# Test-time-training epilogue: one compact variance tile, spread by products, and a norm interleaved with the output product

## The chip, the cores and the metric

One Trainium2 chip, one core. The metric is the device time of one execution in microseconds (us); lower is better. The program is a stack of eight layers with one barrier between each two; the change lies in the fifth, the test-time-training layer `ttt2`.

## The reference, cut to what matters

`x` has 2 sequences of 1024 tokens of 256 values. The fifth layer adds to it (32 heads of 8 values):

```python
def _ln(x, gamma, beta):
    mu = x.mean(-1, keepdims=True)
    var = x.var(-1, keepdims=True)
    return gamma * ((x - mu) / jnp.sqrt(var + EPS)) + beta
...
    out = xq + _ln(Z1_bar, ln_w, ln_b)        # by head, 8 values
...
out = ys.transpose(1, 0, 3, 2, 4).reshape(Bb, Ll, HS)
out = _ln(out, post_norm_weight, post_norm_bias)   # by token, 256 values
return out @ o_w.T
```

`Z1_bar` comes from a scan over 64 mini-batches of 16 tokens. The change touches what follows the scan: the norm by head, the addition of `xq`, the norm by token, the output product and the residual. The scan keeps its head means at zero, so the variance by head is the mean of eight squares.

## The kernel before

All 2048 tokens are worked on at once. Features lie on partitions: `zT` (the memory of `xn`) holds the scan's result as 2 chunks of 128 features (`c`) by 2048 tokens, `z2` (the memory of `xnT`) its squares, `qT` the queries. Tokens are cut into 4 chunks of 512 (`ch`), or 16 tiles of 128 (`t`). Every engine runs its own list of instructions in order and waits on semaphores.

The layer begins with 30 loads on SP's queue; `w_in` counts them, and VectorE (L2233 on) starts its first weight products when all have landed. Then come the norm, the projections, and the scan: 64 steps, each a chain of some 25 VectorE instructions with TensorE products between them. GpSimd (POOL) does one thing in the scan, `k_tok` (L1985): two products of 128x256 by step, some two steps ahead.

The epilogue, in the order of its chain:

1. ScalarE squares `zT` into `z2` (L2216, 8 pieces of 128x512). TensorE multiplies each piece by `same_head` (L2139): the result is the variance by head, already spread over all 128 partitions, a PSUM bank for each. ScalarE takes the root into `rstdT` (L2221).
2. VectorE, chunk after chunk, in four steps of two pieces: reciprocal (L2422), `zT` times it (L2424), times `gamma` plus `beta` (L2426), plus `qT` (L2428). A step waits for the whole step before it.
3. TensorE sums over the 256 features with `ones` (L2146: the mean by token, spread over all partitions); VectorE subtracts it (`centre`, L2410), one chunk behind step 2; ScalarE squares into `z2` (L2226).
4. When all is centred, 16 tiles: TensorE multiplies by `w_post` (L2157) and sums the squares (L2160), in four PSUM banks; ScalarE takes the root (L2230), VectorE the reciprocal (L2439), and adds the scaled product to `x` (L2441).

Ahead of step 2 VectorE copies the row `v_row` out of PSUM (L2401) and adds it to all of `x` (L2403, one instruction).

## Time and profile before

| what | value |
|---|---|
| runs | 2376.75 us median of 3 (2375.14 to 2376.85) |
| the profiled execution | 2376.08 us, of which its span is 2374.4 us |
| busy share of the span | PE 74%, DVE 61%, ACT 37%, POOL 29% |
| mean granted TensorE clock | 0.816 of full speed |
| epilogue of the layer | from 1763.0 us (the scan's last output) to 1842.7 us (the last residual) |

PE is TensorE's matmul side, PEld its weight loads, DVE is VectorE, ACT ScalarE, POOL GpSimd, SP the engine that issues DMAs. Times of rows are microseconds from the start of the span. An instruction's row has its start, its length, engine, line, operation, and tiles as out<-in; "xN" after it says that N of them in a row were merged into one line, and a bracket at the end how long the engine was idle before and who ended that. Each f32 product stands as two matmuls (two passes). [...]

### The profile page before, as it was taken

Reading aid. Unit: us, or ns where it says so; the run is one execution under the profiler, and the core shown is the slowest. Engines: PE = TensorE matmul, PEld = TensorE weight load, DVE = VectorE, ACT = ScalarE, POOL = GpSimd, SP = SyncE. Lnnn points to the kernel's source line nnn. Section 1 sums busy time; section 2 is a strip of 40 time slices with the busy share of each in tenths; the row PEclk is TensorE's granted clock in tenths of the full one; section 3 lists DMA queues with packets and bytes.
Section 4 is the critical chain, followed back from the end, with each engine's and each line's share of the span. In section 5 each row is a group of like instructions: output and inputs, shape, how many; then the busy total and the mean of one; then the engine's idle time right before and its main releaser. Section 6 shows DMA issues by size and latency. Waiting matters only on the chain. (4 is left out here: it accounts for less than half of the span.)

```text
span 2374.4 us, 40450 instructions
## 1 busy us (share of the span) xinstructions
PE 1753.4 (74%) x14921; PEld 1226.5 (52%) x14921; DVE 1451.3 (61%) x3650; ACT 883.0 (37%) x1998; POOL 688.8 (29%) x801
## 2 busy tenths in 40 slices
PE   4599999987998336664397878888875497856662
PEld 2344444565776125654165657777764264535442
DVE  4476677341223569999786268888887864462222
ACT  2145655421222143333442145555541471442220
POOL 4211111014002426664631012222210401036884
PEclk9789999978999669998698865555556797867997
DMA  3611020072422112221001710000000100066856
GB/s 104 153 15 35 22 55 2 1 244 93 134 63 70 43 47 77 75 71 54 0 2 31 132 20 2 2 2 2 2 2 0 38 1 25 8 198 156 179 95 157
DMA packets 113247, 143.10 MB, mean 60 GB/s; under 512 B 36663, under 2 KB 93532, under 8 KB 112924
## 3 DMA queue, kind: packets, MB, share of 16 engines
q1 hardware_dynamic: 95516, 111.13, 16.8%
q0 software_dynamic: 15360, 27.28, 5.7%
q8 instruction: 122, 2.00, 0.4%
q10 hardware_dynamic: 2176, 2.10, 0.3%
q14 instruction: 73, 0.60, 0.1%
HBM read 97.42 MB, written 43.02 MB: 59 GB/s over the span
## 5 line engine op out<-in xcount | busy, mean ns | idle before, releaser
L577 DVE TENSOR_REDUCE a_negmax<-ps 128x1 f32<-128x512 f32 (+3 forms) x384 | 207.5, 556 | 82.7 <-PE ps L408 37.7
L543 ACT ACTIVATE a_prob<-ps 128x1024 f32<-128x1024 f32 (+1 forms) x192 | 155.4, 811 | 109.5 <-PE ps L438 71.2
L1228 POOL TENSOR_TENSOR s_drive<-s_size,s_b_wide 128x1024 f32<-128x1024 f32 x64 | 150.7, 2356 | 138.2 <-DVE s_h L1383 70.8
L1985 POOL TENSOR_TENSOR t_k_tok<-t_packed,t_head_w 128x256 f32<-128x256 f32 x128 | 77.4, 626 | 385.2 <-PE ps L2071 339.5
L1283 PE MATMUL ps<-ident,s_part 128*128 128x128 f32 x1024 | 130.3, 281 | 64.8 <-DVE s_part L1391 64.8
L1283 PEld LDWEIGHTS ps<-ident,s_part 128*128 128x128 f32 x1024 | 124.3, 195 | 75.4 <-DVE s_part L1391 70.7
L1383 DVE TENSOR_TENSOR_SCAN s_h<-ps,s_drive 128x1024 f32<-128x1024 f32 x64 | 146.6, 2290 | 2.6 <-POOL s_drive L1228 2.6
L2187 ACT ACTIVATE t_k_wide<-t_kT,t_row_head 128x64 f32<-128x64 f32 x512 | 127.9, 331 | 28.7 <-DVE t_qT L2303 28.7
L97 PE MATMUL ps<-ident,xn 128*128 128x128 f32 x224 | 45.6, 368 | 120.5 <-DVE xn L84 118.8
L405 PE MATMUL ps<-a_k_stack,a_q_stack 96*128 96x512 bf16 (+3 forms) x384 | 131.1, 345 | 4.6 <-DVE a_negmax L577 2.8
L1332 ACT ACTIVATE ps<-s_dt,s_a_neg 128x1024 f32<-128x1024 f32 x64 | 71.6, 1118 | 165.8 <-DVE s_h L1383 156.8
L1061 DVE TENSOR_TENSOR m_h<-m_silu,ps 128x341 f32<-128x341 f32 x55 | 28.3, 514 | 141.9 <-ACT m_silu L943 141.9
L3303 DVE TENSOR_TENSOR m_hT<-m_silu,ps 96x128 f32<-96x128 f32 x64 | 18.1, 283 | 151.9 <-ACT m_silu L3230 151.9
L1511 PE MATMUL ps<-f_xpart,f_w1T 128*128 128x512 bf16 x384 | 93.2, 398 | 20.1 <-DVE f_w2T L2532 11.4
L3111 POOL DMA_INDIRECT acc_rows<-m_ye,m_row_i x64 | 100.7, 1574 | 23.8 <-issue 17.4
L1523 PE MATMUL ps<-f_w2T,f_hpart 128*128 128x256 bf16 x768 | 92.5, 281 | 20.3 <-DVE f_hpart L1494 20.3
L434 PE MATMUL ps<-a_q_stack,a_k_stack 99*128 99x512 bf16 (+3 forms) x384 | 104.0, 332 | 0.8 <-ACT a_q_stack L530 0.7
L97 PEld LDWEIGHTS ps<-ident,xn 128*128 128x128 f32 x224 | 34.8, 190 | 131.2 <-DVE xn L84 125.9
L451 PE MATMUL ps<-a_prob,a_v 128*17 128x256 f32 (+3 forms) x1536 | 100.0, 333 | 2.8 <-DVE a_o L586 2.3
L2071 PE MATMUL ps<-t_g,t_k_tok 128*64 128x8 f32 x1024 | 65.8, 255 | 48.4 <-DVE t_g L2385 48.4
L878 PE MATMUL ps<-m_w,m_xeT 128*128 x312 | 96.8, 452 | 0.0
L1523 PEld LDWEIGHTS ps<-f_w2T,f_hpart 128*128 128x128 bf16 x768 | 76.3, 101 | 36.2 <-DVE f_hpart L1494 22.7
(471 smaller groups left out, 4357.7 us busy)
## 6 DMA issues: line engine op xcount, KB each, us to landing
s_b_wide<-s_b_rows SPq DMA_DIRECT2D x32, 512.0 KB, 3.7
m_w_gu<-L_ffn_gate_up SPq DMA_DIRECT2D x64, 192.0 KB, 3.5
a_parts<-a_part SPq DMA_DIRECT2D x48, 128.0 KB, 2.0
a_q_stack<-a_parts SPq DMA_DIRECT2D x96, 64.0 KB, 2.8
a_k_stack<-a_parts SPq DMA_DIRECT2D x96, 64.0 KB, 2.9
m_w_d<-L_ffn_down SPq DMA_DIRECT2D x64, 96.0 KB, 3.8
m_w<-L_ffn_w13T SPq DMA_DIRECT2D x2, 2728.0 KB
m_xe_rows<-m_zeros SPq DMA_DIRECT2D x13, 384.0 KB, 6.1
```

Source lines behind the costliest of these rows:

```text
L405: mm = pe.matmul(ps[:, bank, 0:w], q_stack[0:SROWS, g % 2, j, b * S + qt * P:b * S + (qt + 1) * P], k_stack[0:SROWS, g % 2, j, b * S + h * ...
L434: mm = pe.matmul(ps[:, bank, q0:CH], k_stack[0:MROWS.stop, g % 2, j, b * S + kb * P:b * S + (kb + 1) * P], q_stack[0:MROWS.stop, g % 2, j, ...
L451: mm = pe.matmul(ps[32 * j:32 * j + VROW, O_BANK, at], v[:, b * TPB + kb, g * QUAD + j, :], prob[:, every % 2, j, at], start=kb + e == 0, ...
L543: act.activation(prob[:, s % 2, i % 2 * 2:i % 2 * 2 + 2, q0:CH], ps[:, bank:bank + 2, q0:CH], ACT.Exp).then_inc(exp_ready, 1)
L577: dve.tensor_reduce(negmax[:, g % 2, r, h, i:i + 1], ps[:, PIECE_BANK + every % 2, 0:w], AX.X, ALU.max, negate=True).then_inc(max_ready, 1)
L878: mm = pe.matmul(ps[:, GU_BANK + 2 * (u % 2) + v, 0:HID], tokens[c], w13[:, whose, c, v * HID:(v + 1) * HID].rearrange("p a n -> p (a n)") ...
L1228: pool.tensor_tensor(drive[:, s % 2, :], dtx[:, c, span(i)], b_wide[:, i % WIDE, :], ALU.mult).then_inc(drive_ready, 1)
L1283: mm = pe.matmul(y_at(t, s % DC), part[:, s % 2, t * P:(t + 1) * P], ident[:, :], start=False, stop=s % PER_B >= PER_B - DC, skip_group_ch ...
L1383: dve.tensor_tensor_scan(h[:, s % 2, :], wide(DECAY_BANK), drive[:, s % 2, :], 0.0, ALU.mult, ALU.add).then_inc(h_ready, 1)
L1523: mm = pe.matmul(f.ps[:, DOWN_BANK + d % 2, 0:D], f.hpart[:, b, ch % 2, m, t * P:(t + 1) * P], f.w2T[:, m, :], start=m == 0 and b == 0, st ...
L2187: act.activation(k_wide[:, m % 2, :, h, :].rearrange("p (b c) t -> p b c t", b=B), k_in, ACT.Copy, scale=con["row_head"][:, h:h + 1]).then ...
L3111: pool.indirect_dma_start(out=acc_rows[a][:, :], out_offset=bass.IndirectOffsetOnAxis(row_i[:, j:j + 1], 0), in_=ye[:, j % YR, :], in_offs ...
```

## The change

- The constants get two tables, `head_cols` (128x64) and `head_rows` (128x256), and so the layer has two loads more, ahead of the eight of `gamma_tok`.
- Variance: the products take `head_cols` and leave a row for each head: chunk `ch` of 512 tokens fills rows 32*ch to 32*ch+31 of one PSUM bank. So one root on ScalarE (into `rc`, 128x512) and one reciprocal on VectorE serve all tokens. `wide(ch)` spreads the reciprocal over the 128 partitions again, by a product with `head_rows`, in four banks.
- Norm: `normed(ch)` is one instruction for `zT` times `gamma` times the spread reciprocal (from PSUM), and one that adds `qb`, for each of the two pieces. `qb`, the queries plus `beta`, is made by POOL behind its last `k_tok`.
- The row `v_row` is added to `x` by POOL too, in 16 instructions of 128x256.
- Mean, centring, squares, output product and residuals are interleaved by chunks of 512 tokens on all three engines; the output tiles use two PSUM banks in place of four, the means two.
- The sum of squares of a tile is taken in two halves of 64 columns.

The core of the diff:

```diff
+        "head_cols": (p[:, None, None] // TD + np.arange(DC)[:, None] * HEADS_OF == np.arange(TH)) / TD,
+        "head_rows": p[:, None, None] % TH == np.arange(DC)[:, None] * HEADS_OF + p // TD,
...
+                pool.wait_ge(proj_ready, 2 * PROJ)
+                for ch in range(NCH):
+                    at = slice(ch * CH, (ch + 1) * CH)
+                    for c in range(DC):
+                        pool.tensor_tensor(qb[:, c, at], qT[:, c, at], beta[:, c:c + 1].to_broadcast([P, CH]),
+                                           ALU.add).then_inc(qb_ready, 1)
+                pool.wait_ge(row_ready, 2 * DC + 1)
+                for t in range(NT):
+                    pool.tensor_tensor(x[:, t, :], x[:, t, :], v_row[:, :], ALU.add).then_inc(v_in_x, 1)
...
+                def wide(ch):
+
+                    rows = slice(ch * TH, (ch + 1) * TH)
+                    pe.wait_ge(rc_ready, 1)
+                    if ch >= 2:
+                        pe.wait_ge(scaled, DC * (ch - 1))
+                    for c in range(DC):
+                        pe.matmul(ps[:, (ch * DC + c) % 4, :], con["head_rows"][rows, c * P:(c + 1) * P], rc[rows, :],
+                                  start=True, stop=True).then_inc(wide_done, 1)
...
+                wide(0)
+                wide(1)
+                mean(0)
+                wide(2)
+                mean(1)
+                wide(3)
+                project(0)
+                mean(2)
+                project(1)
+                mean(3)
+                project(2)
+                project(3)
...
+                act.wait_ge(var_done, NCH)
+                act.activation(rc[:, :], ps[:, VAR_BANK, :], ACT.Sqrt, bias=eps1[:, 0:1]).then_inc(std_ready, 1)
...
+                squares(0)
+                squares(1)
+                for ch in range(NCH):
+                    deviations(ch)
+                    if ch + 2 < NCH:
+                        squares(ch + 2)
...
-                dve.tensor_tensor(x[:, :, :], x[:, :, :], spread_over(v_row[:, :], 1, NT), ALU.add).then_inc(v_in_x, 1)
...
+                        dve.scalar_tensor_tensor(zT[:, c, at], zT[:, c, at], gamma[:, c:c + 1], ps[:, (ch * DC + c) % 4, :],
+                                                 ALU.mult, ALU.mult).then_inc(scaled, 1)
...
+                        dve.wait_ge(qb_ready, ch * DC + c + 1)
+                        dve.tensor_tensor(zT[:, c, at], zT[:, c, at], qb[:, c, at], ALU.add).then_inc(y_ready, 1)
```

Where POOL's list leaves the scan, it read before (the branch and the ISA instruction are the layer's barrier):

```order
L1971 MEMSET t_ones 128x128
L1972 IOTA t_steps_of 128x16
L1985 TENSOR_TENSOR t_k_tok<-t_packed,t_head_w 128x256 x128
L1946 UNCONDITIONAL_BRANCH
L3370 ISA
```

and now:

```order
L1979 MEMSET t_ones 128x128
L1980 IOTA t_steps_of 128x16
L1993 TENSOR_TENSOR t_k_tok<-t_packed,t_head_w 128x256 x128
L2002 TENSOR_TENSOR t_qb<-t_qT,t_beta 128x512 x8
L2006 TENSOR_TENSOR x<-x,t_v_row 128x256 x16
L1954 UNCONDITIONAL_BRANCH
L3434 ISA
```

The 24 additions stand directly behind the last `k_tok`, the first eight of them with no wait that the scan's end would set.

VectorE from the row `v_row` on, before (the first two chunks of four):

```order
L2401 COPY t_v_row<-ps 128x256
L2403 TENSOR_TENSOR x<-x,t_v_row 128x4096
L2422 RECIPROCAL t_rstdT<-t_rstdT 128x512 x2
L2424 TENSOR_TENSOR xn<-xn,t_rstdT 128x512 x2
L2426 TENSOR_SCALAR xn<-xn,t_gamma,t_beta 128x512 x2
L2428 TENSOR_TENSOR xn<-xn,t_qT 128x512 x2
L2422 RECIPROCAL t_rstdT<-t_rstdT 128x512 x2
L2424 TENSOR_TENSOR xn<-xn,t_rstdT 128x512 x2
L2426 TENSOR_SCALAR xn<-xn,t_gamma,t_beta 128x512 x2
L2428 TENSOR_TENSOR xn<-xn,t_qT 128x512 x2
L2410 TENSOR_TENSOR xn<-xn,ps 128x512 x2
```

and now (up to the first residual):

```order
L2461 COPY t_v_row<-ps 128x256
L2493 RECIPROCAL t_rc<-t_rc 128x512
L2475 SCALAR_TENSOR_TENSOR xn<-xn,t_gamma,ps 128x512 x2
L2480 TENSOR_TENSOR xn<-xn,t_qb 128x512 x2
L2475 SCALAR_TENSOR_TENSOR xn<-xn,t_gamma,ps 128x512 x2
L2480 TENSOR_TENSOR xn<-xn,t_qb 128x512 x2
L2468 TENSOR_TENSOR xn<-xn,ps 128x512 x2
L2475 SCALAR_TENSOR_TENSOR xn<-xn,t_gamma,ps 128x512 x2
L2480 TENSOR_TENSOR xn<-xn,t_qb 128x512 x2
L2468 TENSOR_TENSOR xn<-xn,ps 128x512 x2
L2475 SCALAR_TENSOR_TENSOR xn<-xn,t_gamma,ps 128x512 x2
L2480 TENSOR_TENSOR xn<-xn,t_qb 128x512 x2
```

One reciprocal stands where eight stood, a chunk's norm is four instructions in place of eight, and the addition to all of `x` is gone from the list.

TensorE from the product for `v_row` on, before:

```order
L2131 MATMUL ps<-t_w_o,t_w_k 128x256 x2
L2139 MATMUL ps<-xnT,t_same_head 128x512 x8
L2146 MATMUL ps<-xn,t_ones 128x512 x8
L2157 MATMUL ps<-t_w_q,xn 128x256 x2
L2160 MATMUL ps<-t_ones,xnT 128x1 x2
```

and now (up to the second output tile):

```order
L2149 MATMUL ps<-t_w_o,t_w_k 128x256 x2
L2157 MATMUL ps<-xnT,t_head_cols 32x512 x8
L2168 MATMUL ps<-t_rc,t_head_rows 128x512 x4
L2181 MATMUL ps<-xn,t_ones 128x512 x2
L2168 MATMUL ps<-t_rc,t_head_rows 128x512 x2
L2181 MATMUL ps<-xn,t_ones 128x512 x2
L2168 MATMUL ps<-t_rc,t_head_rows 128x512 x2
L2193 MATMUL ps<-t_w_q,xn 128x256 x2
L2198 MATMUL ps<-t_ones,xnT 64x1 x4
L2193 MATMUL ps<-t_w_q,xn 128x256 x2
```

Eight products of 512 columns are new, and the first output tile stands ahead of the last two pairs of means.

## Rows read from the trace of the kernel before

**Rows 1.** Timeline, start of the layer: start us, length, engine, line, operation, tiles.
```profile
1297.25 0.43 SPq L1950 DMA_DIRECT2D t_until<-ttt_until  x1
1297.72 0.43 SPq L1950 DMA_DIRECT2D t_same_head<-ttt_same_head  x1
...
1303.24 0.69 DVE L2238 TENSOR_TENSOR t_w_target<-t_w_tok 128x512 f32<-128x512 f32 x1 [3.03 <-DMA t_gamma_tok<-L_attn_gamma_heads]
```

**Rows 2.** Timeline, three of the scan's last steps, VectorE and GpSimd.
```profile
1743.90 1.21 POOL L1985 TENSOR_TENSOR t_k_tok<-t_packed,t_head_w 128x256 f32<-128x256 f32 x2 [4.61 <-PE ps L2071]
1743.99 0.41 DVE L2331 TENSOR_TENSOR t_w_wide<-ps,t_row_head 128x256 f32<-128x256 f32 x1
...
1744.52 0.67 DVE L2340 TENSOR_TENSOR t_gain_rate<-t_gain,t_packed 128x64 f32<-128x64 f32 x1
...
1749.66 1.21 POOL L1985 TENSOR_TENSOR t_k_tok<-t_packed,t_head_w 128x256 f32<-128x256 f32 x2 [4.55 <-PE ps L2071]
...
1752.15 0.23 DVE L2359 TENSOR_TENSOR t_Zg<-t_Zc,t_gain_rate 128x64 f32<-128x64 f32 x1
...
1753.09 0.22 DVE L2371 TENSOR_TENSOR t_Hr<-t_H,t_rroot 128x64 f32<-128x64 f32 x1
...
1756.05 0.22 DVE L2340 TENSOR_TENSOR t_gain_rate<-t_gain,t_packed 128x64 f32<-128x64 f32 x1
```

**Rows 3.** Timeline, the layer behind: the same two engines.
```profile
1860.07 2.26 POOL L1459 TENSOR_TENSOR xnT<-xnT,f_xpart 128x512 f32<-128x512 f32 x2 [15.56 <-ACT f_xpart L1441]
...
1872.86 15.03 DVE L2535 TENSOR_TENSOR x<-x,f_b 128x256 f32<-128x256 f32 x16
...
1875.21 1.33 POOL L1454 TENSOR_TENSOR f_xpart<-xnT,f_xpart 128x512 bf16<-128x512 f32 x1
```

**Rows 4.** Timeline, the epilogue up to the first scaling.
```profile
1765.97 7.67 PE L2139 MATMUL ps<-xnT,t_same_head 128*128 128x512 f32 x16
...
1773.68 0.69 ACT L2221 ACTIVATE t_rstdT<-ps,t_eps 128x512 f32<-128x512 f32 x1 [0.17 <-PE ps L2139]
1777.68 1.29 DVE L2424 TENSOR_TENSOR xn<-xn,t_rstdT 128x512 f32<-128x512 f32 x2
```

**Rows 5.** Busy time by stretch: us, each engine busy (x instructions), PEclk, DMA.
```profile
1774.00:1819.50 45.50, 14.92 (x17) 5.06 (x18) 41.30 (x38) 4.05 (x7) 0.00 (x0) 0.58 0.00 0
1819.50:1843.00 23.50, 22.17 (x129) 20.18 (x127) 11.65 (x34) 5.41 (x18) 0.00 (x0) 0.95 0.00 1
```

**Rows 6.** Groups by line, 1763 to 1843.5: busy us, mean ns, idle before.
```profile
L2422 DVE RECIPROCAL t_rstdT<-t_rstdT 128x512 f32<-128x512 f32 x8 | 26.2, 3321 | 0.2 <-DVE xn L2428 0.2
...
L2410 DVE TENSOR_TENSOR xn<-xn,ps 128x512 f32<-128x512 f32 x8 | 5.1, 684 | 2.9 <-PE ps L2146 2.5
```

**Rows 7.** Busy time by stretch, for the granted clock (third from the end).
```profile
1767.00:1768.00 1.00, 1.00 (x4) 0.45 (x3) 1.00 (x1) 0.81 (x2) 0.00 (x0) 0.87 0.00 0
...
1777.00:1778.00 1.00, 0.00 (x0) 0.00 (x0) 0.90 (x2) 0.00 (x0) 0.00 (x0) 0.75 0.00 0
...
1821.00:1822.00 1.00, 1.00 (x6) 0.91 (x6) 0.01 (x1) 0.67 (x2) 0.00 (x0) 0.56 0.00 0
```

**Rows 8.** Timeline, the last output tiles.
```profile
1838.91 1.11 PE L2157 MATMUL ps<-t_w_q,xn 128*128 128x256 f32 x4
...
1840.22 1.11 PE L2157 MATMUL ps<-t_w_q,xn 128*128 128x256 f32 x4
...
1842.20 0.48 DVE L2441 SCALAR_TENSOR_TENSOR x<-ps,t_post_std,x 128x256 f32<-128x256 f32 x1
```

**Rows 9.** Timeline, TensorE in earlier layers: narrow products between full ones.
```profile
816.84 1.90 PE L1241 MATMUL ps<-xnT,s_w_x 128*32 128x512 f32 x4
818.67 1.98 PE L1238 MATMUL ps<-xnT,s_w_x 128*128 128x512 f32 x4
...
1281.10 1.10 PE L1628 MATMUL ps<-f_ones,f_sq 128*64 128x1 f32 x32
1282.13 2.79 PE L1523 MATMUL ps<-f_w2T,f_hpart 128*128 128x256 bf16 x24
```

More of the change, by code:

```diff
@@ L2132, in _ @@
                 mm.then_inc(row_done, 1)
-                for i in range(PROJ):
-                    c, ch = i % DC, i // DC
-                    pe.wait_ge(z2_ready, i + 1)
-                    if i >= 4:
-                        pe.wait_ge(std_ready, i - 3)
-                    pe.matmul(ps[:, i % 4, :], con["same_head"][:, :], z2[:, c, ch * CH:(ch + 1) * CH], start=True,
-                              stop=True).then_inc(var_done, 1)
-                pe.wait_ge(row_ready, 2 * DC + 1)
-                for ch in range(NCH):
-                    pe.wait_ge(y_ready, DC * (ch + 1))
+                pe.wait_ge(zT_ready, STEPS2)
@@ new lines, in _ @@
+                for ch in range(NCH):
+                    rows = slice(ch * TH, (ch + 1) * TH)
+                    pe.wait_ge(z2_ready, DC * (ch + 1))
+                    for c in range(DC):
+                        mm = pe.matmul(ps[rows, VAR_BANK, :], con["head_cols"][:, c * TH:(c + 1) * TH],
+                                       z2[:, c, ch * CH:(ch + 1) * CH], start=c == 0, stop=c == DC - 1)
+                    mm.then_inc(var_done, 1)
+                def wide(ch):
+                    rows = slice(ch * TH, (ch + 1) * TH)
+                    pe.wait_ge(rc_ready, 1)
+                    if ch >= 2:
+                        pe.wait_ge(scaled, DC * (ch - 1))
+                    for c in range(DC):
+                        pe.matmul(ps[:, (ch * DC + c) % 4, :], con["head_rows"][rows, c * P:(c + 1) * P], rc[rows, :],
+                                  start=True, stop=True).then_inc(wide_done, 1)
@@ L2145, in _, with mean @@
+                def mean(ch):
+                    pe.wait_ge(y_ready, DC * (ch + 1))
+                    if ch == 0:
+                        pe.wait_ge(row_ready, 2 * DC + 1)
+                    if ch == 1:
+                        pe.wait_ge(std_ready, 1)
+                    if ch >= 2:
+                        pe.wait_ge(centred, DC * (ch - 1))
                     for c in range(DC):
-                        mm = pe.matmul(ps[:, 4 + ch, :], ones[:, :], zT[:, c, ch * CH:(ch + 1) * CH], start=c == 0,
-                                       stop=c == DC - 1)
+                        mm = pe.matmul(ps[:, MEAN_BANK + ch % 2, :], ones[:, :], zT[:, c, ch * CH:(ch + 1) * CH],
+                                       start=c == 0, stop=c == DC - 1)
@@ L2409, in centre, with normed @@
                         at = zT[:, c, ch * CH:(ch + 1) * CH]
[L2410 to L2413 removed]
+                        dve.tensor_tensor(at, at, ps[:, MEAN_BANK + ch % 2, :], ALU.subtract).then_inc(centred, 1)
+                def normed(ch):
                     at = slice(ch * CH, (ch + 1) * CH)
[L2415 to L2433 removed]
@@ L2434, in _ @@
-                centre(NCH - 1)
-                dve.wait_ge(v_in_x, 1)
-                for t in range(NT):
-                    dve.wait_ge(pstd_ready, t + 1)
-                    dve.reciprocal(post_std[:, t:t + 1], post_std[:, t:t + 1]).then_inc(prstd_ready, 1)
-                    dve.wait_ge(prstd_ready, t + 1)
-                    dve.scalar_tensor_tensor(x[:, t, :], ps[:, t % 4, 0:D], post_std[:, t:t + 1], x[:, t, :], ALU.mult,
-                                             ALU.add).then_inc(res_ready, 1)
+                    for c in range(DC):
+                        dve.wait_ge(wide_done, ch * DC + c + 1)
+                        dve.scalar_tensor_tensor(zT[:, c, at], zT[:, c, at], gamma[:, c:c + 1], ps[:, (ch * DC + c) % 4, :],
+                                                 ALU.mult, ALU.mult).then_inc(scaled, 1)
@@ new lines, in normed, with residuals @@
+                    for c in range(DC):
+                        dve.wait_ge(scaled, ch * DC + c + 1)
+                        dve.wait_ge(qb_ready, ch * DC + c + 1)
+                        dve.tensor_tensor(zT[:, c, at], zT[:, c, at], qb[:, c, at], ALU.add).then_inc(y_ready, 1)
+                def residuals(ch):
+                    for t in range(ch * TPC, (ch + 1) * TPC):
+                        dve.wait_ge(pstd_ready, t + 1)
+                        dve.reciprocal(post_std[:, t:t + 1], post_std[:, t:t + 1]).then_inc(prstd_ready, 1)
+                        dve.wait_ge(prstd_ready, t + 1)
+                        dve.wait_ge(v_in_x, t + 1)
+                        dve.scalar_tensor_tensor(x[:, t, :], ps[:, PROJ_BANK + t % 2, 0:D], post_std[:, t:t + 1], x[:, t, :],
+                                                 ALU.mult, ALU.add).then_inc(res_ready, 1)
@@ L2445, in forward2 @@
+                dve.wait_ge(std_ready, 1)
+                dve.reciprocal(rc[:, :], rc[:, :]).then_inc(rc_ready, 1)
+                normed(0)
+                normed(1)
+                centre(0)
+                normed(2)
+                centre(1)
+                normed(3)
+                residuals(0)
+                centre(2)
+                residuals(1)
+                centre(3)
+                residuals(2)
+                residuals(3)
 def forward2(core):
```

84 lines of the change are left out of this document (33 added, 51 removed).

## Prediction, made before the changed kernel ran

> **What bounds the kernel now.** I read the span in slices first, then the busy time by stretch in the fifth layer, then the timeline of its epilogue; the rest of the program is untouched and only shifts, since a barrier stands behind the layer. The epilogue is a chain of three stages. Up to 1774 it goes by squares, variance products and roots: the sixteen passes run from 1765.97 to 1773.64 and the last root starts at 1773.68 [rows 4]. From 1774 to 1819.5 VectorE is the bound, busy 41.3 of 45.5 us while TensorE works 14.9 [rows 5]; 26.2 us of it are the eight reciprocals of 3.32 us [rows 6]. From 1819.5 TensorE is the bound, 22.2 of 23.5 us [rows 5], with a tile every 1.31 us (1838.91 to 1840.22), and the last residual ends at 1842.68 [rows 8]. So the reader should see one stage in which TensorE and ScalarE wait for VectorE, and one behind it in which VectorE waits for TensorE: the change removes most of the first and lays the two over each other.
>
> **Part 1, the loads: +0.96 us.** Two loads are added ahead of the last eight. SP issues one each 0.47 to 0.48 us (1297.25 to 1297.72), and VectorE sat idle 3.03 us until the last load had landed [rows 1]. Nothing covers that: VectorE's weight products are first in the layer, and every product behind them waits. The price is 2 x 0.48 = 0.96; between 0 (if landing and not issue sets the end) and 1.0.
>
> **Part 2, `qb` on POOL beside the scan: +7.1 us.** The eight additions stand behind the last `k_tok`, which ends at 1749.66 + 1.21 = 1750.87, while the scan ends only at 1763. They are free for POOL, but not for VectorE. In each step VectorE's L2340, which reads two tiles of SBUF, takes 0.67 us when it meets a `k_tok` and ends with it; in the last steps, with POOL idle, it takes 0.22. L2331 at 1743.99 reads one operand from PSUM, meets the same `k_tok`, and takes its usual 0.41 [rows 2]. The next layer shows what happens when both engines have many such additions: sixteen on VectorE, 128x256, fill 15.03 us, and POOL's beside them take 1.33 each, one for one, where undisturbed POOL needs 2.26/2 = 1.13 [rows 3]. So the two take turns.
>
> Each of POOL's eight (128x512, the same size as those) thus gets between two of VectorE's instructions of two SBUF operands. A turn with a VectorE instruction of 64 elements I put at 1.15 us: at least POOL's own 1.13, at most the 1.30 that a turn with 256 elements shows. VectorE's chain from 1750.87 on: the second product of that step (the one behind L2340) waits for POOL's first and so ends 1.1 us late; half of that is slack against ScalarE's squares, but L2359 (1752.15) then meets POOL's second and is 1.1 late all the same. The six behind it, up to L2371 (1753.09), are all of the blocked kind, and took 0.94 us together [rows 2]; in turns they take 6 x 1.15 = 6.9. That is 1.1 + 6.9 - 0.94 = 7.1 us, all of it on the scan's chain, since `g`, TensorE's update and the next step wait for it. Bounds: 6.0 if the first addition slips into the idle time of the squares, 8.0 with turns of 1.30, 8 x 1.13 = 9.0 if every addition is paid in full, and 0 if they do not meet.
>
> The other sixteen additions, 128x256, wait for `v_row`. That comes while VectorE waits for the variance, and they need 16 x 0.6 = 9.7 us (half of a pair of 1.21 [rows 2] each), against some 15 us until the first addition of `qb` on VectorE, and some 26 until the first residual, which reads their result. Only the one reciprocal runs beside them. No row shows a reciprocal beside POOL: 0 to 0.6 us, one addition; I take 0, as it has one input, nearer to L2331 than to L2340. [...]
>
> **Part 3, the epilogue: -23.5 us.** In times of before (the scan's delay left out):
> - To the last variance product nothing changes: eight products of 512 columns as before, to 1773.64 [rows 4]. Then one root (0.69) and one reciprocal (3.32), and TensorE starts to spread at 1777.8. Before, VectorE began to scale at 1777.68 [rows 4]: the first reciprocal could start early, now it waits for all chunks. Nothing is gained up to here.
> - From 1777.8 TensorE's list up to the first output tile is eight spreads and four of means for two chunks: twelve products. One took 7.67/8, or 0.86 at the full clock (two passes of 0.43), so 10.3 us. [...] It went up again at 1767.1 after work since 1764.1, and at 1821.9 after work since 1815.9 [rows 7], so 3.0 to 6.0 us; 4.5 of half clock cost 2.25. VectorE needs four instructions of some 0.61 (pairs of 1.29 [rows 4]) for a chunk, and two for `centre` (0.684 each [rows 6]); the new one of three operands reads PSUM as `centre` does and gets its time. That makes 3.7 us a chunk, beside 3.4 of TensorE's for the same chunk (four products), so neither waits long. First tile: 1777.8 + 10.3 + 2.25 = 1790.4, against 1819.5 before.
> - Then 16 tiles and the four products of the last two means. A tile was 1.31 [rows 8]. Its eight narrow passes: 32 of that form took 1.03 (1281.10 to 1282.13), or 0.26 for eight, against 0.36 now. But a group of four narrow passes took 1.83 (816.84 to 818.67) in place of 4 x 0.43 [rows 9], so going to another form and back costs some 0.1. So 1.21 to 1.41; I keep 1.31. Sum: 21.0 + 4 x 0.86 = 24.4.
> - Waits that the interleaving adds: tile 2 needs residual 0, which stands behind the norm of chunk 3 on VectorE (1.0 us), and tiles 6 and 10 wait for roots that stand behind a chunk's squares on ScalarE (1.1 each): 3.2. Two banks alone cost nothing: a bank is free about 1.15 us after its tile, and the tile between takes 1.31.
> - From the last tile's end to the last residual 1.15 as before (1840.22 + 1.31 to 1842.68 [rows 8]).
>
> End: 1790.4 + 24.4 + 3.2 + 1.15 = 1819.15; against 1842.68 that is -23.5. VectorE's work from 1774 on falls from 53 us (41.3 + 11.7 [rows 5]) to some 29 (3.3, and 40 steps of about 0.65: 16 of the norm, 8 of `centre`, 16 residuals), so it stays below TensorE. Behind the barrier the next layer loads its weights only then, so all of it shows.
>
> [...]
>
> **Sum.** Against the profiled execution: 2376.08 + 0.96 + 7.1 - 23.5 = 2360.6. The median of the runs is 0.67 above it, so **2361.3**.
>
> **The rivals.**
> - *POOL's additions cost the scan nothing.* For it: only their own consumers wait for them, 20 us later. Against it: L2340 in each step. Then 2361.3 - 7.1 = 2354.2.
> - *The clock stays half until the output tiles.* TensorE's work comes in pieces here, as VectorE feeds it, and in 1816 to 1821.9 it worked six us at half. Twelve products then take 20.6 in place of 12.6; VectorE, not TensorE, sets some of them, so about 5 us of the 8 show: 2366.
> - *Slower than before.* Before, the output tiles stood packed at the end and ran at full clock; now waits for residuals and roots lie between the chunks. If these hold the clock at half through the tiles too, all of TensorE's 34.7 us behind 1777.8 (10.3 + 24.4) are paid twice: less the 2.25 counted that is +32, less the 3.2 of waits that vanish in it +29, and the time 2390. It turns slower than before once the half clock lasts some 42 us, as (42 - 4.5)/2 - 3.2 is the gain of 15.5. Against it: the gaps are 1 us, and the clock held for 3.9 us of idleness behind 1773.6 [rows 7].
> - *The change does not do what it says*, and more than one reciprocal of 512 columns is left: the order of VectorE's instructions shows one, so this gets no chance.
>
> **How the numbers follow.** The forecast gets 0.72, the free additions 0.08, the half clock up to the tiles 0.11, something between that and no change 0.04, slower 0.05. Low end: with POOL at 6.0 and tiles of 1.21 the forecast's own low is 2358.6, and I go to 2355.5, most of the way to the first rival. High end: 9.0 for POOL, tiles of 1.41 and a root or two more in the way give 2365; the second rival is at 2366, so 2367. A measurement can tell about 0.2%, 4.75 us, from no change: faster 0.91 (the first three), same 0.04, slower 0.05.
>
> **What would show it.** In the profile of the changed kernel: L2359 to L2371 of the step in which `qb` runs stretch to about 1.15 us each, and POOL's eight to as much; the scan's last output comes about 8 us later than 1763.0; from there to the last residual it takes some 56 us in place of 79.7; one reciprocal of 3.3 us; the granted clock at 0.5 for 3 to 6 us from the first spread on and 1.0 behind; tiles of 1.2 to 1.4 us with three gaps of about 1 us. Wrong would be a scan that ends on time, a clock that falls again among the tiles, or VectorE as the last releaser of the tiles.

## The result, and the profile after

The changed kernel takes 2359.9 us (median of 6 executions, 2354.4 to 2368.3) against 2374.8 for the kernel before beside it: a ratio of 0.9942, 95% interval 0.9921 to 0.9963, which is 13.8 us less. The forecast was 2361.3, its range 2355.5 to 2367.0. The median of six is here the middle between 2355.2 and 2364.6: no execution took that time.

That median hides two groups of times. The experiments below run the change ten times more, unedited. Of these 16 executions ten took from 2351.0 to 2357.0 and six from 2364.6 to 2370.4, none between; the median of all is 2355.7. The profiled execution (2366.8 us, span 2365.1) is of the upper group. One profile of the upper group and two of the lower differ in TensorE's clock in the epilogue, as the experiments show. The mean granted clock over the whole span fits that in all 16 executions: 0.815 to 0.818 in the upper six, 0.821 to 0.825 in the lower ten.

The timeline of the change (start us, length, engine, line, operation, tiles; bracket: idle time before, and what ended it):

```profile
1299.15 0.33 SPq L1958 DMA_DIRECT2D t_head_cols<-ttt_head_cols  x1
1299.52 0.43 SPq L1958 DMA_DIRECT2D t_head_rows<-ttt_head_rows  x1
...
1305.82 0.69 DVE L2298 TENSOR_TENSOR t_w_target<-t_w_tok 128x512 f32<-128x512 f32 x1 [5.11 <-DMA t_gamma_tok<-L_attn_gamma_heads]
...
1751.28 8.02 POOL L2002 TENSOR_TENSOR t_qb<-t_qT,t_beta 128x512 f32<-128x512 f32 x8
1751.33 1.07 DVE L2402 TENSOR_TENSOR t_aim_rate<-t_packed 128x64 f32<-128x64 f32 x1
...
1753.08 0.32 DVE L2419 TENSOR_TENSOR t_Zg<-t_Zc,t_gain_rate 128x64 f32<-128x64 f32 x1
...
1754.32 1.07 DVE L2424 TENSOR_TENSOR t_H<-t_Zg,t_rroot 128x64 f32<-128x64 f32 x1
1755.32 1.07 DVE L2426 TENSOR_TENSOR t_u<-t_u,t_rroot 128x64 f32<-128x64 f32 x1
...
1759.31 0.21 DVE L2433 TENSOR_REDUCE t_sumHu<-t_Hu 128x8 f32<-128x64 f32 x1
...
1769.03 0.23 DVE L2377 TENSOR_TENSOR xn<-ps,t_bT 128x64 f32<-128x64 f32 x1 [1.84 <-PE ps L2124]
...
1772.17 3.80 PE L2157 MATMUL ps<-xnT,t_head_cols 128*32 128x512 f32 x16
...
1776.73 3.35 DVE L2493 RECIPROCAL t_rc<-t_rc 128x512 f32<-128x512 f32 x1 [4.03 <-ACT t_rc L2270]
...
1780.14 3.79 PE L2168 MATMUL ps<-t_rc,t_head_rows 32*128 32x512 f32 x8 [4.16 <-DVE t_rc L2493]
1785.96 3.78 PE L2181 MATMUL ps<-xn,t_ones 128*128 128x512 f32 x4 [2.03 <-DVE xn L2480]
...
1800.80 2.08 PE L2193 MATMUL ps<-t_w_q,xn 128*128 128x256 f32 x4
...
1813.88 1.13 PE L2193 MATMUL ps<-t_w_q,xn 128*128 128x256 f32 x4 [0.83 <-DVE x L2489]
...
1826.27 1.13 PE L2193 MATMUL ps<-t_w_q,xn 128*128 128x256 f32 x4
...
1827.67 1.13 PE L2193 MATMUL ps<-t_w_q,xn 128*128 128x256 f32 x4
...
1831.08 0.48 DVE L2489 SCALAR_TENSOR_TENSOR x<-ps,t_post_std,x 128x256 f32<-128x256 f32 x1
```

Read it against before from the top. VectorE's first product of the layer starts at 1305.82 in place of 1303.24 [rows 1]. The eight additions of `qb` start the moment the last `k_tok` is done, and VectorE's products of 64 elements with two operands in SBUF, 0.22 us each before [rows 2], take 1.07 beside them. The scan's last output (the row of `xn` from L2377) starts at 1769.03, 17.7 us after the end of the last `k_tok` in place of 12.1. The sixteen variance passes (the list's eight products, which stand as 16 matmuls in the trace in both kernels) take 3.80 us; before, 7.67 [rows 4]. One reciprocal is left of eight [rows 6]. From the first spread TensorE works until the last tile with three breaks of 2.03 and twice 0.83 us, and a tile takes 1.40 (1826.27 to 1827.67) where it took 1.31 [rows 8]. The end is at 1831.56: 62.5 us after the scan's last output, in place of 79.7.

Busy time by stretch of the same execution (length, PE, PEld, DVE, ACT, POOL busy, each with its instructions, granted clock, DMA):

```profile
1780.00:1800.00 20.00, 17.83 (x24) 5.88 (x24) 11.31 (x18) 2.30 (x4) 3.74 (x6) 0.50 0.00 0
1800.00:1805.00 5.00, 5.00 (x18) 2.86 (x16) 2.60 (x5) 0.26 (x1) 0.00 (x0) 0.50 0.00 0
1805.00:1831.00 26.00, 23.87 (x185) 15.81 (x184) 11.57 (x33) 5.99 (x19) 0.00 (x0) 0.99 0.01 1
```

TensorE is the bound from 1780 on (46.7 of 51 us, VectorE 25.5), but for 25 us of that its clock is granted at 0.50, although it is busy 22.8 of them. A group of four passes of 512 columns takes 3.78 us there; in a1_after, at a clock of 1.00, it takes 1.98.

### The profile page after: what moved, and what is told of

Read it like the earlier page. It is cut to its first block and busy times, and to the rows that moved or that the text cites. A ratio compares the mean times of both kernels' runs of the same rounds, so it can differ in the third digit from the quotient of the medians.

```text
span 2365.1 us, 40577 instructions
## 1 busy us (share of the span) xinstructions
PE 1756.0 (74%) x14984; PEld 1224.5 (52%) x15001; DVE 1425.6 (60%) x3634; ACT 877.6 (37%) x1991; POOL 709.0 (30%) x825
## 5 line engine op out<-in xcount | busy, mean ns | idle before, releaser
L1228 POOL TENSOR_TENSOR s_drive<-s_size,s_b_wide 128x1024 f32<-128x1024 f32 x64 | 151.0, 2360 | 137.9 <-DVE s_h L1383 70.6
L1332 ACT ACTIVATE ps<-s_dt,s_a_neg 128x1024 f32<-128x1024 f32 x64 | 71.6, 1118 | 165.8 <-DVE s_h L1383 156.8
L1511 PE MATMUL ps<-f_xpart,f_w1T 128*128 128x512 bf16 x367 | 90.9, 402 | 21.8 <-DVE f_w2T L2596 12.1
```

The source lines that it names most:

```text
L1228: pool.tensor_tensor(drive[:, s % 2, :], dtx[:, c, span(i)], b_wide[:, i % WIDE, :], ALU.mult).then_inc(drive_ready, 1)
```

## Experiments

Times are medians; each ratio is to the kernel before beside it on the same chip (2377.3 us for a1 to a4, 2374.5 for the c and b runs, 2375.7 for the d runs). The four columns behind are read from each profiled execution: end of the last `k_tok` to the start of the scan's last output; first spread to first output tile; first tile to the end of the last residual; last `k_tok` to the end of the last residual.

| run | us | ratio, 95% | scan | spread | tiles | all |
|---|---|---|---|---|---|---|
| before | 2374.8 | | 12.09 | | 23.21 | 91.8 |
| the change | 2359.9 | 0.9942 (0.9921 to 0.9963) | 17.71 | 20.66 | 30.76 | 80.2 |
| a1_after | 2355.7 | 0.9924 (0.9894 to 0.9954) | 17.69 | 14.07 | 28.68 | 71.4 |
| a2_qb_act | 2350.9 | 0.9890 (0.9874 to 0.9907) | 12.09 | 15.00 | 28.68 | 67.7 |
| a3_warm | 2353.4 | 0.9896 (0.9880 to 0.9913) | 17.71 | 13.82 | 28.68 | 71.6 |
| a4_rows128 | 2355.6 | 0.9911 (0.9894 to 0.9927) | 17.70 | 12.10 | 29.25 | 70.1 |
| c1_serial_var | 2365.0 | 0.9954 (0.9936 to 0.9972) | 17.69 | 18.91 | 28.68 | 80.7 |
| b2_ones128 | 2357.4 | 0.9939 (0.9920 to 0.9958) | 17.70 | 14.07 | 27.80 | 70.6 |
| b1_apart | 2357.1 | 0.9921 (0.9904 to 0.9937) | 17.70 | 18.00 | 24.24 | 70.9 |
| b7_all | 2349.3 | 0.9895 (0.9877 to 0.9912) | 12.09 | 12.14 | 28.67 | 63.7 |
| d1_after | 2355.6 | 0.9936 (0.9911 to 0.9960) | 17.70 | 14.07 | 28.68 | 71.5 |
| d2_qb_act | 2357.4 | 0.9913 (0.9896 to 0.9929) | 12.08 | 20.11 | 33.86 | 76.7 |
| d3_all | 2350.8 | 0.9891 (0.9877 to 0.9906) | 12.07 | 11.07 | 28.66 | 63.7 |
| d4_qb_rows128 | 2349.7 | 0.9882 (0.9868 to 0.9896) | 12.09 | 13.19 | 29.25 | 66.6 |

### The change again: what makes two groups

No edit.

> The changed kernel as it is, beside the others on the same chip. [...] Theory 1, the clock is what splits the runs of this kernel into 2354 to 2355 us (mean granted clock 0.823 to 0.825) and 2365 to 2368 us (0.815 to 0.816): then a run of the lower kind has, between the first spread and the first output tile, some 12.5 us in place of 20.7, and a run of the upper kind 20 to 21. Theory 2, the two kinds come from elsewhere (the scan's loads, the later layers): then both have 20 to 21 us there.

Four executions: 2354.2, 2355.5, 2356.0 and 2368.0. The profiled one is of the lower group. Its windows and its timeline:

```profile
1779.00:1786.00 7.00, 4.78 (x11) 1.72 (x12) 5.10 (x8) 0.00 (x0) 3.65 (x6) 0.57 0.00 1
1786.00:1793.00 7.00, 7.00 (x15) 2.09 (x14) 5.97 (x10) 1.65 (x3) 0.00 (x0) 0.94 0.00 0
1793.00:1821.00 28.00, 25.97 (x201) 17.46 (x200) 14.07 (x39) 6.90 (x22) 0.00 (x0) 1.00 0.00 1
```

```profile
1768.19 4.27 ACT L2267 ACTIVATE xnT<-xn 128x512 f32<-128x512 f32 x8 [5.52 <-DVE xn L2377]
...
1771.08 3.66 PE L2157 MATMUL ps<-xnT,t_head_cols 128*32 128x512 f32 x16
1778.91 2.73 PE L2168 MATMUL ps<-t_rc,t_head_rows 32*128 32x512 f32 x8 [4.17 <-DVE t_rc L2493]
1783.86 3.46 PE L2181 MATMUL ps<-xn,t_ones 128*128 128x512 f32 x4 [2.22 <-DVE xn L2480]
1787.25 1.98 PE L2168 MATMUL ps<-t_rc,t_head_rows 32*128 32x512 f32 x4
...
1792.98 1.13 PE L2193 MATMUL ps<-t_w_q,xn 128*128 128x256 f32 x4
```

The instructions, their order and the scan's delay (17.69 against 17.71) are those of the first profile. Here the clock is at 0.50 only from 1780.0 to 1786.9 and back at 1.0 before the tiles, a group of four passes takes 1.98 in place of 3.78, and the first tile comes 14.07 us after the first spread in place of 20.66. So of the 8.8 us by which the two profiles differ in this stretch (71.4 against 80.2) 6.6 lie ahead of the first tile and 2.1 in the first tiles. The two spans differ by 11.3 us (2353.8 against 2365.1): another 1.1 lies ahead of the last `k_tok` and 1.4 behind the last residual, where the other profiles scatter as much (the end of the last `k_tok` from 1745.8 to 1751.3, the rest behind the layer from 531.7 to 536.1). The medians of the two groups lie 13.6 apart; one profile of the upper group can't place all of that.

### Part 2 alone: the additions of q and beta taken away from the scan

```diff
-                        pool.tensor_tensor(qb[:, c, at], qT[:, c, at], beta[:, c:c + 1].to_broadcast([P, CH]),
-                                           ALU.add).then_inc(qb_ready, 1)
+                        act.activation(qb[:, c, at], qT[:, c, at], ACT.Identity,
+                                       bias=beta[:, c:c + 1]).then_inc(qb_ready, 1)
```

The new lines stand on ScalarE behind the root, while VectorE is at its reciprocal.

> The additions of qb are taken from GpSimd and given to ScalarE, behind the root of the compact variance (eight of 128x512, some 0.6 us each, done about 5 us later and before the first addition of qb needs most of them). Theory 1, the eight additions beside the scan hold VectorE up by 5.7 us, as the trace of the change has it (L2433 at 1759.31 in place of 1753.23, less 0.4 that the layer was late already): 5 to 6 us faster than the change, the step with qb as long as the others (5.77 us). Theory 2, the delay would vanish in a later wait: within 1 us of the change.

```profile
1751.31 0.22 DVE L2425 TENSOR_TENSOR t_u<-t_u,t_rroot 128x64 f32<-128x64 f32 x1
...
1761.70 0.23 DVE L2376 TENSOR_TENSOR xn<-ps,t_bT 128x64 f32<-128x64 f32 x1 [1.83 <-PE ps L2118]
...
1770.12 5.00 ACT L2268 ACTIVATE t_qb<-t_qT,t_beta 128x512 f32<-128x512 f32 x8
```

The same product that took 1.07 takes 0.22 again, and the scan's end is 12.09 us behind the last `k_tok`, as before to the hundredth. So POOL's eight additions cost the scan 5.6 us, and ScalarE does them in 5.0, the first 3.5 of it beside VectorE's reciprocal. Of the 5.6, 4.9 show in the medians of the two kernels here; the same edit, run again below, did not show them.

### The pause ahead of the first spread, filled

```diff
+                for i in range(5):
+                    pe.matmul(ps[:, PROJ_BANK + 1, :], con["same_head"][:, :], kT[:, 0, 0:CH], start=True, stop=True)
```

These stand between the variance products and the spreads, into a bank that nobody reads at that time. The question is whether the clock is at 0.50 behind the first spread because TensorE stands still ahead of it, for 4.16 us in the change, or for another reason, such as VectorE feeding it in pieces. Before the run the author's estimate for the first was a first tile 8 to 10 us earlier than in the upper group (twelve products in 10.5 to 12 us in place of 20.7), for the second a gain under 4 us.

> Five products of 128x128 by 512 columns, whose result nobody reads, are put between the last variance product and the first spread, where TensorE waits 4.2 us for the root and the reciprocal. [...]

```profile
1770.39 4.56 PE L2162 MATMUL ps<-t_kT,t_same_head 128*128 128x512 f32 x10
1774.88 1.99 PE L2171 MATMUL ps<-t_rc,t_head_rows 32*128 32x512 f32 x8
1779.47 3.57 PE L2184 MATMUL ps<-xn,t_ones 128*128 128x512 f32 x4 [2.60 <-DVE xn L2483]
```

The eight spread passes take 1.99 us, and the clock stands at 1.00 in each window of 1 us from 1770 to 1779. But TensorE then waits 2.60 us for VectorE's first norm, and the clock is at 0.50 from 1779.3 to 1782.7: the first means take 3.57. What is saved ahead is lost there, and the first tile comes 13.8 us after the spread, 0.25 sooner than in the lower group and 6.8 sooner than in the upper, short of the 8 to 10 of the estimate. The median is 2.3 us lower than that of the change beside it, but the two intervals overlap. None of its four executions is above 2355.9.

### Spreads of 128 rows

```diff
-        "head_rows": p[:, None, None] % TH == np.arange(DC)[:, None] * HEADS_OF + p // TD,
+        "head_rows": p[:, None, None, None] == np.arange(NCH)[:, None, None] * TH + np.arange(DC)[:, None] * HEADS_OF + p // TD,
...
-                        pe.matmul(ps[:, (ch * DC + c) % 4, :], con["head_rows"][rows, c * P:(c + 1) * P], rc[rows, :],
+                        pe.matmul(ps[:, (ch * DC + c) % 4, :], con["head_rows"][:, (ch * DC + c) * P:(ch * DC + c + 1) * P], rc[:, :],
```

> The spreads take all 128 rows of the compact tile with a table that is zero outside a chunk's 32 rows, in place of 32 rows: same count of passes, same columns, same order. The table is 128x1024 in place of 128x256, one load of the same number. [...] Theory 2, with spreads of 32 rows the clock stays down, and with 128 rows it rises 3 to 6 us after the first spread: first output tile some 12.5 us after the first spread, times 6 to 8 us below the slower kind of the change in every run. A small loss is due either way, as products of different chunks on different rows can overlap in the change (1782.25 and 1783.96 for the first two, so not within a chunk): up to 1.7 us.

```profile
1777.36 5.40 PE L2168 MATMUL ps<-t_rc,t_head_rows 128*128 128x512 f32 x8 [4.16 <-DVE t_rc L2493]
1782.59 1.88 PE L2181 MATMUL ps<-xn,t_ones 128*128 128x512 f32 x4
1784.31 1.88 PE L2168 MATMUL ps<-t_rc,t_head_rows 128*128 128x512 f32 x4
```

The first eight passes take 5.40 us (2.73 in a1_after), as the passes of two chunks no longer overlap; with the clock at 1.0 throughout, the two forms take 3.60 (b7_all) and 1.99 (a3_warm). Yet TensorE has no pause behind them, and the clock, at 0.50 from 1778.5 on, is at 1.00 from 1782.0, by the means. Spreads and means now follow each other in 1.72 us, or 0.43 a pass (1782.59 to 1784.31); with 32 rows they took 1.91 (1784.88 to 1786.79 in a3_warm), so going from one form of the array to the other adds 0.19 here. The first tile comes 12.10 us after the first spread, 2.0 sooner than in the lower group. The four times lie within 2354.2 to 2357.7: no gain in the median, and no upper group.

### One variance row block for all chunks

```diff
-                        mm = pe.matmul(ps[rows, VAR_BANK, :], con["head_cols"][:, c * TH:(c + 1) * TH],
+                        mm = pe.matmul(ps[0:TH, ch, :], con["head_cols"][:, c * TH:(c + 1) * TH],
...
+                for ch in range(NCH):
+                    act.wait_ge(var_done, ch + 1)
+                    op = act.activation(rc[ch * TH:(ch + 1) * TH, :], ps[0:TH, ch, :], ACT.Sqrt, bias=eps1[0:TH, 0:1])
```

> The changed kernel with every chunk's sixteen variance products written to the same 32 rows (one bank for each chunk, four roots of 32 x 512 in place of one of 128 x 512), so that nothing else is different in what is computed. Theory 1: in the changed kernel the products of different chunks ran beside each other because each chunk wrote other columns of the array, which is why the last one landed 3.8 us after the last output of the scan was there less the wait ahead of it, where before it was 7.67. Then the variance products take 7.0 to 7.9 us here, the last output of the scan to the last of them 10.3 to 11 in place of 6.8, and the run is 3 to 4.5 us longer than the change's lower kind of run (2354 to 2356): about 2359. Theory 2: the products were short for another reason (VectorE's outputs come later, so less is left behind the last one): then they take about 3.8 here too, and the time is 2354 to 2357.

```profile
1770.92 8.14 PE L2156 MATMUL ps<-xnT,t_head_cols 128*32 128x512 f32 x16
```

Sixteen passes of the same form and size, in the same order, take 8.14 us, against 3.66 in a1_after, where each chunk has its own 32 columns. Theory 1 is shown here: products that lay on different columns of the array ran beside each other, at 0.23 us a pass (3.66 / 16) in place of 0.51. The stage is 2.2 times as fast for it. That figure holds for this stage alone: both stages ran their first 2.1 to 2.2 us at a clock of 0.50, and in a1_after the last squares were ready only at 1772.46 (1768.19 + 4.27), 1.4 us after the first pass. The time is 6 us above the expected 2359. In the profiled execution the clock took a late course (18.91 us from spread to tile, 4.8 over a1_after); the other three, 2361.2 to 2366.4, have no profile.

### Sums of squares undivided

```diff
-                        for k in range(2):
-                            at = t * P + k * (P // 2)
-                            for c in range(DC):
-                                mm = pe.matmul(ps[k * (P // 2):(k + 1) * (P // 2), bank, D:D + 1], z2[:, c, at:at + P // 2],
+                        for c in range(DC):
+                            mm = pe.matmul(ps[:, bank, D:D + 1], z2[:, c, t * P:(t + 1) * P], ones[:, 0:1], start=c == 0,
```

> The changed kernel with the sums of squares of a tile of 128 tokens by four products of 128 columns, where the change has two sets of four of 64 columns. Theory 1: passing from the full array to half of its columns and back costs each of the sixteen tiles 0.08 to 0.1 us (1.395 in the change, 1.31 before): then a tile takes about 1.31 here, the first tile to the end 28.68 falls to 27.3 and the time by 1.0 to 1.6 us, to about 2353.5 to 2354 where the granted clock is as in the change's lower kind of run. Theory 2: the turn of the two banks between TensorE and VectorE sets 1.395: then nothing is saved (28.5 to 28.8; 2354 to 2356).

```profile
1801.80 1.13 PE L2193 MATMUL ps<-t_w_q,xn 128*128 128x256 f32 x4 [0.91 <-DVE x L2487]
...
1813.78 1.11 PE L2193 MATMUL ps<-t_w_q,xn 128*128 128x256 f32 x4
...
1815.09 1.11 PE L2193 MATMUL ps<-t_w_q,xn 128*128 128x256 f32 x4
```

A tile is back at 1.31 us, so the halves cost 0.085 each, and not the two banks. From the first tile to the end 0.88 us is saved of the 16 x 0.085 = 1.4: each of two waits for a bank grows by 0.08, the third tile starts 0.07 later behind the second, and the rest is not located. In the time it can't be seen: seven executions spread from 2353.1 to 2369.2 over both groups and between (2360.4).

### Without the interleaving

```diff
-                project(0)
                 mean(2)
-                project(1)
                 mean(3)
-                project(2)
-                project(3)
+                for ch in range(NCH):
+                    project(ch)
```

VectorE's residuals and ScalarE's squares and roots are grouped in the same way.

> The changed kernel without its interleaving: means, centring and squares of all four chunks first, then all sixteen output tiles without a break, with the same variance tile and spreads. Theory 1: the interleaving is worth little, since it moves means, not removes them: the first tile starts 3.5 to 6 us later than in the change, the first tile to the end is 22 to 23.5 us in place of 28.7, and the time is within 2 us of the change's lower kind of run (2353 to 2358). Theory 2: it hides VectorE's centring and the squares behind tiles, so without it TensorE waits for them: 4 to 8 us slower, 2359 to 2363. Theory 3: the means one after the other, without VectorE's centring between them, are cheaper than among the tiles: 3 us faster or more, 2351 or less.

```profile
1778.66 2.79 PE L2168 MATMUL ps<-t_rc,t_head_rows 32*128 32x512 f32 x8 [4.17 <-DVE t_rc L2489]
...
1796.66 1.03 PE L2193 MATMUL ps<-t_w_q,xn 128*128 128x256 f32 x4
...
1820.42 0.48 DVE L2485 SCALAR_TENSOR_TENSOR x<-ps,t_post_std,x 128x256 f32<-128x256 f32 x1
```

The first tile comes 3.9 us later after the spread (18.00), and the tiles take 4.4 less (24.24): together 42.2 us, against 42.75 in a1_after, with the clock at 0.50 for the same 6.8 us in both. Theory 1: interleaving by 512 tokens is worth nothing here. The gain of Part 3 stays without it.

What that gain is made of no run takes apart. VectorE's busy time shows the weights: reciprocals of 512 columns fell from 26.2 to 3.4 us, the norm's other instructions from 14.4 to 11.1, and the addition to all of `x`, 4.4 us, left its list. That addition (L2403) kept VectorE until 1771.09, although the first root was done at 1768.36; so by these rows an estimate of 2.7 us could have come from moving it alone, which is not tested.

### Together, and again on one chip

b7_all and d3_all have the four edits at once (additions on ScalarE, idle products, spreads of 128 rows, undivided sums); d4_qb_rows128 has the first and the third; d1_after and d2_qb_act are the change and the first edit again.

> The changed kernel with four edits at once, for a faster version: the additions of q and beta on ScalarE behind the root instead of on POOL beside the scan (4.9 us saved alone), five idle products of 128 x 512 between the variance products and the first spread, spreads of 128 rows in place of 32, and undivided sums of squares. Theory 1: the gains add up: the scan back at its old length (-5.6 us), the clock at 1.0 from the first spread on or soon after (-2 us or more), -1.4 for the sums: 2345 to 2348. Theory 2: they lie on the same stretch and the means wait for ScalarE's additions instead: 2349 to 2352, as with the first edit alone.

> The changed kernel again, unchanged, to stand beside the next three on one chip, and to count its two kinds of run. Theory 1 (how long the clock stays at 0.50 after the first spread makes the two kinds): runs fall at 2354 to 2357 and at 2363 to 2369 and few between, the upper ones with the lower mean clock; 3 to 6 of 10 above 2360. Theory 2 (they were two chips' difference): all within 3 us of each other on this chip.

> The changed kernel with the additions of q and beta on ScalarE behind the root, in no place beside the scan, as run before: 2348 to 2352, 4 to 6 us under the lower kind of the changed kernel, and no run above 2356 if it again has no upper kind.

> The version with all four edits again (additions on ScalarE, five idle products ahead of the first spread, spreads of 128 rows, undivided sums of squares). Its profiled execution went from the end of the last token rows of the keys to the last residual in 63.7 us, and that with the additions on ScalarE alone in 67.7. Theory 1: these 4.0 us are real: 2345 to 2348 on this chip, an interval that lies below that of the additions alone. Theory 2: they are taken back by the scatter of what lies outside or by other executions: within 1.5 us of the additions alone.

> The changed kernel with the additions on ScalarE and the spreads of 128 rows, without the idle products and with the sums of squares divided as in the change. Theory 1: the spreads of 128 rows bring the clock up earlier, and that carries most of the 4.0 us between the additions alone and the version with all four edits: 2346 to 2349. Theory 2: the idle products carry it: 2350 to 2352, as with the additions alone.

The change once more shows two groups on one chip: 2351.0 to 2357.0 four times, 2369.9 and 2370.4. The additions on ScalarE alone, for which an upper limit of 2356 was expected, missed it: 2348.9, 2351.4, 2356.0, 2358.8, 2362.2, 2362.6. Their median (2357.4) is not below that of the change beside it (2355.6), and the intervals overlap, although the scan again ends 12.08 us behind the last `k_tok`. So the edit takes 5.6 us out of the scan in both trials, and a gain in the time shows in the medians of the first chip only. The profile is one of the long ones:

```profile
1773.62 3.01 PE L2162 MATMUL ps<-t_rc,t_head_rows 32*128 32x512 f32 x8 [4.16 <-DVE t_rc L2492]
1778.89 3.78 PE L2175 MATMUL ps<-xn,t_ones 128*128 128x512 f32 x4 [2.25 <-DVE xn L2479]
...
1801.33 2.07 PE L2187 MATMUL ps<-t_w_q,xn 128*128 128x256 f32 x4
```

```profile
1785.00:1790.00 5.00, 5.00 (x6) 1.18 (x4) 2.40 (x4) 0.18 (x1) 0.00 (x0) 0.50 0.00 0
1790.00:1795.00 5.00, 5.00 (x8) 2.26 (x8) 3.19 (x5) 1.15 (x2) 0.00 (x0) 0.50 0.00 0
1795.00:1800.00 5.00, 5.00 (x25) 3.31 (x25) 2.08 (x6) 0.52 (x2) 0.00 (x0) 0.50 0.00 0
```

The first four tiles there take 2.53 each, at 0.50 (with a product of 2.07), and the last `k_tok` to the end 76.7 us, where a2_qb_act, the same kernel, took 67.7. So the long half clock does not hang on POOL's additions beside the scan: it was seen only with the pause ahead of the spreads, spreads of 32 rows and the wait behind them (a2_qb_act and b1_apart, with all three, have no long time in their four each, too few to say more). Where the pause was filled or the spreads had 128 rows (a3, a4, b7, d3, d4) none of 20 executions was above 2357.7; the change has 6 of 16 above 2364. So they go together; which of the three makes it is not shown. In b7_all the clock does not fall at all:

```profile
1770.00:1775.00 5.00, 5.00 (x13) 2.23 (x12) 3.46 (x2) 5.00 (x9) 5.00 (x8) 1.00 0.00 0
1775.00:1780.00 5.00, 3.42 (x9) 1.27 (x8) 4.89 (x6) 0.13 (x1) 2.80 (x5) 1.00 0.00 0
1780.00:1785.00 5.00, 5.00 (x13) 2.25 (x12) 5.00 (x9) 1.15 (x2) 0.00 (x0) 1.00 0.00 2
```

Both profiles with all four edits take 63.7 us from the last `k_tok` to the end, 4.0 less than a2_qb_act; but their times (2349.3, 2350.8) are those of the first edit alone where its clock came back early (theory 2), and d4_qb_rows128, with two of the edits, is level with them, between what its two theories had. On its own chip d3_all is 6.6 us below the median of the first edit alone, which has the long times there. The stages behind the layer, which no edit touches, took from 531.7 to 536.1 us in the profiles of all runs, and 4 us can be lost in that. What is shown: the additions on ScalarE with spreads of 128 rows are faster than both kernels, 0.9882 (0.9868 to 0.9896) beside 0.9936 (0.9911 to 0.9960) for the change on the same chip, 26 us less in median than before (2349.7 against 2375.7) and with none of its four executions above 2352.5. Not settled: why, in the change itself, the clock sometimes returns 8 us after the first spread and sometimes after 25. The moment of its fall does not tell: in the change's long profile it fell 2.1 us ahead of the first spread (at 1778.0), in its two short ones 1.1 and 1.2 behind it, but in a2_qb_act 1.3 ahead with the return 8.9 us after the spread, and in d2_qb_act 0.8 behind with the return after 31.5.

## Why the prediction was right, and where it was not

The sign and the range held, and the median came within 1.4 us of the forecast, but that closeness is luck: three of the six executions fell in each group, and no execution is within 4 us of 2361.3 from below, nor within 3 from above. The median of all 16, 2355.7, is at the low end of the range. The forecast's own mechanism is the lower group (ten executions, median 2354.6), and it was 6.7 us too slow for that: about 0.8, 1.5 and 2.5 us in its three parts, all to the same side, and 2.0 because the kernel before ran at 2374.8 beside it and not at 2376.75. The lower group lies at the price of the rival with free additions, 2354.2, but not by its mechanism, as the additions did cost 5.6 us. The rival with half clock up to the output tiles, priced at 2366 and given 0.11, is the upper group (median 2368.2), in 6 of 16 executions: its mechanism was seen, and as a share of executions its chance was far too low. It had 5 of 8 us show; 8.1 did (20.66 in place of 12.6), and another 2.1 in the first tiles.

- **What bounds the kernel: right.** VectorE's stage of eight reciprocals is gone, and TensorE is the bound from the first spread on, but for the wait of some 2 us for the first norm.
- **Part 1, +0.96: right where it was put, gone further on.** From the issue of `t_gamma_row` to VectorE's first product it was 12.92 us before and 13.85 to 15.55 in the thirteen profiles with the two loads (median +1.20). But from the same issue to the end of the last `k_tok` it was 460.55 before and 460.1 to 461.4 with them, mean 460.73. So 0.2 us arrives at the last `k_tok`, within the scatter; "every product behind them waits" held for the first ones only. What takes the delay up is not shown.
- **Part 2, +7.1: right in kind, 1.5 too large.** The term measured 5.6, below its own lower bound of 6.0. The turns go one for one, as foreseen, but in 1.00 us (8.02 / 8, and 1754.32 to 1755.32), not 1.15, less even than the 1.13 that POOL took for the same size [rows 3]. The six instructions took 5.15 more in place of 5.96, and L2419 (before, L2359) started 0.48 late in place of 1.1, and was itself hardly held (0.32).
- **POOL's additions to `x`, 0: right.** The reciprocal beside them, which has one input, took 3.35 us against 3.32 [rows 6], 0.03 more, where the products with two operands in SBUF went from 0.22 to 1.07 beside the additions of `qb`.
- **Part 3, "To the last variance product nothing changes": wrong, by 3.7 to 3.9 us to the good** (10.68 from the scan's last output to the last variance product before, 6.81 to 6.95 in the change's profiles). The step took a product of 32 columns for as long as one of 128, and c1_serial_var shows that this was so only for one after the other: 8.14 us on the same 32 columns, 3.66 in a1_after with columns of its own for each chunk.
- **"neither waits long" and 4.5 us of half clock: too small.** From the first spread to the first tile 12.6 us were forecast. The lower group takes 14.07: TensorE waits 2.2 us for the first norm, and the clock is at 0.50 from 1780.0 to 1786.9, while spreads of two chunks overlapping (2.73 for eight passes) give some back. The upper group takes 20.66, with 25 us at 0.50 from the first spread on. One reading of the rows was a little off: a clock of 0.87 in 1767 to 1768 [rows 7] puts its rise at 1767.3 and not 1767.1, so the bounds of the half clock are 3.2 and 6.0. Its fall is in the same rows: 0.75 in 1777 to 1778, so at 1777.5, 3.9 us behind the end of the last variance pass and 0.3 ahead of the 1777.8 at which the forecast starts its spreads.
- **Tiles: right as a sum.** From the first tile to the last residual 24.4 + 3.2 + 1.15 = 28.75 us were forecast, and 28.68 measured. That is luck too, as two errors met in it: a tile was 1.395 and not 1.31 (16 x 0.085 = 1.4 too little), and the waits were two of 0.83, at tiles 6 and 10 (counted from 0), and not 3.2 (1.5 too much). The wait at tile 2 did not come in the change's profiles; in a4_rows128, where the first tile is earlier, it was 0.62. The bound from the rows of narrow products [rows 9], 1.41, was the better value. A change of form cost time here: 0.085 us for a tile (1.395 against 1.31 in b2_ones128), 0.19 between spread and mean (1.91 in a3_warm against 1.72 in a4_rows128).

Epilogue in all: -23.5 forecast; -26.0 in a1_after and -17.2 in the first profile (79.72 against 53.73 and 62.53). With +0.2 and +5.6 that makes -20.2 and -11.4. The medians of the two groups lie 20.2 and 6.6 below the 2374.8 of before, so the upper group is 5 us slower than the stretch explains. For the profiled execution itself 2 us are missing (span 2365.1 against 2374.4, so -9.3), and 1.8 of them lie behind the layer (533.5 us after the last residual, 531.7 before).

Of the signs, the single reciprocal, the clock that falls and rises once and tiles within 1.2 to 1.4 at full clock came as named; VectorE's turns are 1.07 for 1.15, the scan's end 6 us late for 8, the gaps among the tiles two of 0.83 for three of about 1. The half clock "for 3 to 6 us from the first spread on" ended 8 us after the first spread in one group and 25 in the other.

## What to carry to other kernels

Work put on POOL beside a serial chain on VectorE was not free here, where the chain's instructions read two tiles of SBUF: short ones each took as long as a whole one of POOL's (1.07 us in place of 0.22, with a turn of 1.00), so give it to ScalarE, or let it wait until the chain is done. Where a pause ahead of dense TensorE work is made by a short chain of other engines, price the work behind it at both clock levels (here 1.98 us for four passes of 512 columns at 1.00, 3.78 at 0.50), and don't give the longer half clock a small chance (here it came in 6 of 16 executions). Filling the pause, or a form that runs on without a second wait, had no long time in 20 executions; alone, neither had a median clearly below the lower group's (2353.4 and 2355.6 against 2354.6). Before an order is rewritten for overlap, ask whether the gain isn't in the smaller work itself: here it stayed when the interleaving was taken out. And look at the single times before a median is compared with a forecast: it can lie where no execution does.

## What the runs showed of the hardware that was not expected

- The clock stayed at 0.50 for 25 us while TensorE was busy 22.8 of them (the change), and in two other profiles of the same program it came back 8 us after the first spread.
- Passes of 512 columns in four column groups of the array took 0.23 us each (3.66 / 16), one after another 0.51 (8.14 / 16), in both cases with the first 2.1 to 2.2 us at a clock of 0.50; spreads on two row groups 0.25 each at 1.00 (1.99 / 8), on one 0.48 (1.91 / 4, the change of form included).
- A VectorE product of 64 elements with two operands in SBUF, in turns with a POOL addition of 512, takes 1.07 us in place of 0.22, and a turn 1.00.
